# Three fused attention layers and an MLP on one core: another order of the engines' work in each tick

## The edit

On each engine the blocks of one tick are listed in another order, and some one-time jobs (clearing, gates, the ticks of the MLP's parts) move to other ticks. On TensorE, attend's second half of the unit before moves ahead of `scores`, directly behind attend's first half, which ends the tick before; keyed scores' first half then follows scores' first half. In the second half of a tick keyed scores stand ahead of scores. Nothing that is computed changes. Counted by where neighbouring blocks of a unit use another tile, the order before has seven changes a unit and the order after has five. GpSimd's bias sum of a unit moves one tick later and its split of the rest moves ahead of its split of the maximum.

```diff
 TensorE
             for tick in range(FIRST, LAST):
+                if unit(tick - 1):
+                    attend(tick - 1, 1)
                 if unit(tick + 3) and tick + 3 > 0:
                     scores(tick + 3, 0)
-                if unit(tick - 1):
-                    attend(tick - 1, 1)
                 if unit(tick):
                     keyed_scores(tick, 0)
-                g = attention(front(tick, -7))
-                if g is not None:
-                    project_qk(g, 1)
-                if unit(tick - 2):
-                    project_out(tick - 2)
                 if unit(tick + 2):
                     turn_max(tick + 2)
-                if unit(tick - 1):
-                    turn_summed(tick - 1)
...
+                if unit(tick - 2):
+                    project_out(tick - 2)
                 g = front(tick, -9)
                 if g is not None and g > 1:
                     transpose_normed(g, 0)
+                g = attention(front(tick, -7))
+                if g is not None:
+                    project_qk(g, 1)
+                if unit(tick - 1):
+                    turn_summed(tick - 1)
+                if unit(tick):
+                    keyed_scores(tick, 1)
...
                 if unit(tick + 3) and tick + 3 > 0:
                     scores(tick + 3, 1)
-                if unit(tick):
-                    keyed_scores(tick, 1)
 ScalarE
                 if unit(tick):
                     exponentials(tick, 0)
+                g = front(tick, -9)
+                if g is not None:
+                    modulate(g, 0, True)
                 g = attention(front(tick, -7))
                 if g is not None:
                     first_part(g, 1)
-                g = front(tick, -9)
-                if g is not None:
-                    modulate(g, 0, True)
                 g = front(tick, -8, 1)
                 if g is not None:
                     modulate(g, 1, True)
+                g = front(tick, -8, 1)
+                if g is not None:
+                    modulate(g, 1, False)
                 if unit(tick):
                     exponentials(tick, 1)
-                g = front(tick, -9)
-                if g is not None:
-                    modulate(g, 0, False)
...
+                if unit(tick - 1):
+                    attn_with_bias(tick - 1)
+                g = attention(front(tick, -7))
+                if g is not None:
+                    copy_values(g)
+                g = front(tick, -9)
+                if g is not None:
+                    modulate(g, 0, False)
```

More of the change, by code:

```diff
@@ L193, in build @@
         LAST = 57
[L194 to L197, removed]
+        UP_AT = (41, 42, 44, 44, 44, 45, 46, 46, 48, 48, 49, 50, 51, 52, 52, 53)
+        DOWN_AT = (49, 50, 51, 51, 53, 54, 55, 56)
+        GELU_AT = (48, 49, 51)
+        ADD_AT = (50, 52, 52, 52, 53, 53, 53, 54)
         ACT_NORMS = (0,)
@@ L234, in at_tick @@
             uses = []
+            uses += [("max", tick + 2)] * unit(tick + 2)
+            g = front(tick, -8, 1)
+            uses += [("norm", g, 1)] * (g is not None and g > 1)
+            uses += [("gate",)] * (tick == 1)
+            uses += [("proj", tick - 2)] * unit(tick - 2)
+            g = front(tick, -9)
+            uses += [("norm", g, 0)] * (g is not None and g > 1)
             g = attention(front(tick, -7))
             uses += [("k", g)] * (g is not None)
-            uses += [("proj", tick - 2)] * unit(tick - 2)
-            uses += [("max", tick + 2)] * unit(tick + 2)
             uses += [("out", tick - 1)] * unit(tick - 1)
-            uses += [("gate",)] * (tick == 1)
-            g = front(tick, -8, 1)
-            uses += [("norm", g, 1)] * (g is not None and g > 1)
-            g = front(tick, -9)
-            uses += [("norm", g, 0)] * (g is not None and g > 1)
             uses += [("down", n) for n in range(B // 2) if DOWN_AT[n] == tick]
+            g = attention(front(tick, -8))
+            uses += [("q", g)] * (g is not None)
             g = attention(front(tick, -7))
             uses += [("v", g)] * (g is not None)
-            uses += [("late",)] * (tick == 2)
-            g = attention(front(tick, -8))
-            uses += [("q", g)] * (g is not None)
             uses += [("turn", tick - 1)] * unit(tick - 1)
             uses += [("up", n) for n in range(MLP * B // PER) if UP_AT[n] == tick]
+            uses += [("late",)] * (tick == 2)
             uses += [("attn", tick)] * unit(tick)
@@ L377, in _ @@
             for tick in range(FIRST, LAST):
+                g = attention(front(tick, -6))
+                if g is not None:
+                    move_parts(g, 0, True)
+                g = attention(front(tick, -6))
+                if g is not None:
+                    move_parts(g, 1, True)
                 g = attention(front(tick, -4))
@@ L380, in _ @@
                     move_parts(g, 1, False)
-                g = attention(front(tick, -7))
-                if g is not None:
[L383 to L390, removed]
-                if g is not None:
-                    move_parts(g, 1, True)
                 g = attention(front(tick, -8))
@@ L395, in _ @@
                     move_parts(g, 0, False)
+                if unit(tick + 2):
+                    move_max(tick + 2)
                 if 0 <= tick - FIRST - 0 < 7:
                     load_later(tick - FIRST - 0)
+                if tick == 0:
+                    put_gates()
+                if 0 < tick - 0 <= B:
+                    spread_gate(tick - 1)
             for q in range(8):
@@ L590, in _ @@
             for tick in range(FIRST, LAST):
+                if unit(tick - 1):
+                    attend(tick - 1, 1)
                 if unit(tick + 3) and tick + 3 > 0:
                     scores(tick + 3, 0)
-                if unit(tick - 1):
-                    attend(tick - 1, 1)
                 if unit(tick):
                     keyed_scores(tick, 0)
+                if unit(tick + 2):
+                    turn_max(tick + 2)
+                g = front(tick, -8, 1)
+                if g is not None and g > 1:
+                    transpose_normed(g, 1)
+                if tick == 1:
+                    gates()
+                if unit(tick - 2):
+                    project_out(tick - 2)
+                g = front(tick, -9)
+                if g is not None and g > 1:
+                    transpose_normed(g, 0)
                 g = attention(front(tick, -7))
@@ L599, in _ @@
                     project_qk(g, 1)
-                if unit(tick - 2):
-                    project_out(tick - 2)
-                if unit(tick + 2):
-                    turn_max(tick + 2)
                 if unit(tick - 1):
                     turn_summed(tick - 1)
[L606 to L610, removed]
-                g = front(tick, -9)
-                if g is not None and g > 1:
-                    transpose_normed(g, 0)
+                if unit(tick):
+                    keyed_scores(tick, 1)
                 for n in range(B // 2):
@@ L618, in _ @@
                     scores(tick + 3, 1)
-                if unit(tick):
-                    keyed_scores(tick, 1)
+                g = attention(front(tick, -8))
+                if g is not None:
+                    project_qk(g, 0)
                 g = attention(front(tick, -7))
@@ L623, in _ @@
                     project_v(g)
-                if tick == 2:
-                    late_modulations()
-                g = attention(front(tick, -8))
-                if g is not None:
-                    project_qk(g, 0)
                 if unit(tick - 1):
@@ L633, in _ @@
                         mlp_up(n // MLP, n % MLP)
+                if tick == 2:
+                    late_modulations()
                 if unit(tick):
@@ L806, in _ @@
                     modulate(g, 1, True)
+                g = front(tick, -8, 1)
+                if g is not None:
+                    modulate(g, 1, False)
                 if unit(tick):
                     exponentials(tick, 1)
+                if tick in GELU_AT:
+                    activate_hidden(GELU_AT.index(tick))
+                g = front(tick, -10)
+                if g is not None and g > 1:
+                    normalise_act(g, 0)
+                g = attention(front(tick, -8))
+                if g is not None:
+                    first_part(g, 0)
+                if unit(tick - 1):
+                    attn_with_bias(tick - 1)
+                g = attention(front(tick, -7))
+                if g is not None:
+                    copy_values(g)
                 g = front(tick, -9)
@@ L811, in _ @@
                     modulate(g, 0, False)
-                if tick == -1:
+                if tick == -2:
                     clear_values(2)
[L814 to L824, removed]
-                if unit(tick - 1):
[L826 to L829, removed]
                 for n in range(MLP * B // PER):
@@ L1026, in _ @@
                     add_branch(tick - 2)
```

(25 more changed lines are left out.)

## The program it belongs to

```python
xq, xkv = ada_ln(x_q, ...), ada_ln(x_kv, ...)
q, k, v = heads(xq @ Wq + bq), heads(xkv @ Wk + bk), heads(xkv @ Wv + bv)
scores = einsum('bqhd,bkhd->bhqk', q, k) / sqrt(dh)
attn = softmax(scores, axis=-1)
out = einsum('bhqk,bkhd->bqhd', attn, v).reshape(B, Lq, H)
x = x_q + (out @ Wp + bp)
# then self-attention with gate_a, cross-attention without modulation, and
x = x + gate_m[:, None] * (gelu(modulate(ln(x)) @ W_mlp1 + b_mlp1) @ W_mlp2 + b_mlp2)
```

## Where the time went without the edit

| what | value |
|---|---|
| time, median of 3 runs | 300.95 us (300.92 to 301.36) |
| profiled execution | 303.62 us, its span 301.8 us |
| TensorE matmul busy | 257.1 us (85%) |
| ScalarE busy | 221.1 us (73%) |
| VectorE busy | 218.6 us (72%) |
| GpSimd busy | 135.9 us (45%) |

### Profiler output for the unedited kernel

The page is one execution under the profiler, slowest core; times in us unless marked ns, Lnnn a source line. Parts: engine busy times, 40 slices in busy tenths (PEclk is TensorE's granted clock), DMA queues, the critical chain, the costliest instruction groups (busy, mean ns, idle before and its releaser), DMA issues.

```text
span 301.8 us, 10124 instructions
## 1 busy us (share of the span) xinstructions
PE 257.1 (85%) x3811; PEld 169.9 (56%) x3811; DVE 218.6 (72%) x452; ACT 221.1 (73%) x399; POOL 135.9 (45%) x286
## 2 busy tenths in 40 slices
PE   1847677998898898988999899998898999978995
PEld 1533444655565565565565665656655555544875
DVE  7776864988879878797788988889888787322323
ACT  5245394796986968868788687886877879899940
POOL 8410932734446144344483754847338253160500
PEclk9975997999999999999999999999999999999999
DMA  6095965154343544444322343223432200000111
GB/s 201 1 209 157 216 171 149 32 124 122 92 116 104 132 125 99 111 107 110 109 58 75 89 108 108 58 77 89 109 94 61 66 5 4 4 0 2 35 54 52
DMA packets 34223, 27.44 MB, mean 91 GB/s; under 512 B 4904, under 2 KB 33920, under 8 KB 34176
## 3 DMA queue, kind: packets, MB, share of 16 engines
q1 hardware_dynamic: 32678, 25.54, 32.6%
q10 hardware_dynamic: 1498, 1.26, 1.7%
HBM read 6.46 MB, written 1.06 MB: 25 GB/s over the span
## 4 chain that ended last, share of the span: by engine, by line
PE 38%; ACT 17%; DVE 17%; issue 10%; POOL 10%; DMA 3%; SPq 1%; ACTq 1%; POOLq 0%; DVEq 0%
DVE neg_max L932 10%; PE all_ps L469 8%; PE all_ps L534 7%; PE score_ps L495 5%; ACT normed L705 5%; PE keyed_ps L520 4%; PE all_ps L459 3%; ACT probs L739 3%; POOL rstd L1085 3%; PE all_ps L565 3%; POOL parts L1117 3%; PE all_ps L576 2%; ACT parts L719 2%; PE all_ps L545 2%; DVE x_stats L895 2%
## 5 line engine op out<-in xcount | busy, mean ns | idle before, releaser
L932 DVE TENSOR_REDUCE neg_max<-score_ps 128x8 f32<-128x1024 f32 x96 | 116.9, 1218 | 17.9 <-PE score_ps L495 17.8
L739 ACT ACTIVATE probs<-keyed_ps 128x1024 f32<-128x1024 f32 x96 | 98.1, 1022 | 15.5 <-PE keyed_ps L520 15.3
L534 PE MATMUL all_ps<-probs,values 128*32 128x128 f32 x1536 | 61.7, 280 | 0.3 <-ACT probs L739 0.3
L495 PE MATMUL score_ps<-stack_k,stack_q 62*128 62x128 bf16 x768 | 38.8, 221 | 14.5 <-DVE neg_max L932 7.6
L534 PEld LDWEIGHTS all_ps<-probs,values 128*32 128x32 f32 x1536 | 36.5, 109 | 19.3 <-issue 10.8
L495 PEld LDWEIGHTS score_ps<-stack_k,stack_q 62*128 62x128 bf16 x768 | 22.1, 95 | 34.9 <-DVE neg_max L932 20.1
L520 PE MATMUL keyed_ps<-stack_q,stack_k 64*128 64x128 bf16 x768 | 38.1, 219 | 1.9 <-ACT probs L739 1.2
L1102 POOL CAST max_parts<-neg_max 128x16 bf16<-128x16 f32 x48 | 9.7, 203 | 59.6 <-DVE neg_max L932 59.6
L747 ACT ACTIVATE summed<-all_ps 128x256 f32<-128x256 f32 x48 | 18.2, 380 | 20.6 <-PE all_ps L534 20.6
L520 PEld LDWEIGHTS keyed_ps<-stack_q,stack_k 64*128 64x128 bf16 x768 | 22.9, 94 | 14.4 <-issue 9.5
L469 PE MATMUL all_ps<-normed_t,w_qk 128*128 128x512 f32 x48 | 30.6, 733 | 0.0
(11 more groups left out here) (104 smaller groups left out, 404.0 us busy)
## 6 DMA issues: line engine op xcount, KB each, us to landing
stack_q<-parts SPq DMA_DIRECT2D x72, 128.0 KB, 2.5
stack_k<-parts SPq DMA_DIRECT2D x66, 128.0 KB, 2.5
gate<-gate_d SPq DMA_DIRECT2D x16, 128.0 KB, 3.4
stack_q<-max_rows SPq DMA_DIRECT2D x96, 4.0 KB
xs<-in_x_dram SPq DMA_DIRECT2D x4, 256.0 KB, 3.3
cs<-in_ctx_dram SPq DMA_DIRECT2D x4, 256.0 KB, 4.0
out_dram<-xs SPq DMA_DIRECT2D x8, 128.0 KB, 1.8
stack_k<-parts ACTq DMA_DIRECT2D x6, 128.0 KB, 4.0
```

What stands on the lines that cost most here:

```text
L495: mm = pe.matmul(score_ps[:, e, a * T:(a + 1) * T], stack_q[rows, g % STACKS, CP * c + a, cols], stack_k[rows, g % STACKS, CP * c + a, col ...
L534: mm = pe.matmul(ps[QUAD * a:QUAD * (a + 1), c * T:(c + 1) * T], values[:, u // PER % STACKS, u % PER * PAIRS + CP * c + a, 2 * e:2 * e + ...
L739: act.activation(probs[:, n % 3, :], keyed_ps[:, :, :].rearrange("t e n -> t (e n)"), ACT.Exp, scale=float(D) ** -0.5).then_inc(probs_read ...
L932: dve.tensor_reduce(neg_max[:, u % 2, :, CP * c:CP * (c + 1)], score_ps[:, :, :].rearrange("t e (a k) -> t e a k", k=T), AX.X, ALU.max, ne ...
```

## Forecast, written ahead of the run

TensorE was taken to set the pace mid-kernel, busy 58.93 of 65 us. Savings of 9.6 and 7.6 us less 12 us of new waits gave about 5 us saved: 296 us, range 289 to 304.

## Measured

The kernel now needs 3.5% less time.

The changed kernel takes 291.11 us (median of 4 runs, 289.38 to 292.89) beside 301.15 us before. The ratio is 0.9646, 95% interval 0.9607 to 0.9685: faster by 3.5%, 10.0 us by the medians. The profiled execution took 289.38 us with a span of 287.6 us and is thus the fastest of the four; its span is 14.2 us shorter than that of before, whose profiled execution took 303.62 us, 2.5 us above its median. So the profiles lie further apart than the medians, and of the 14.2 us about 4 us are the choice of executions.

What follows compares the result with a forecast made beforehand.

Steps and rivals of the forecast that it cites:

- two changes of tile: On TensorE, two changes less in each of 48 units at 0.10 us a change, saving 9.6 us.
- the scores' wait for the row maximum: On TensorE, scores' 24 waits on the row maximum, 7.6 us, should mostly go as attend's halves move ahead.
- new waits on ScalarE: Keyed scores' and attend's second halves come sooner after their exponentials; estimated cost 0.25 us a unit, 12 us.
- The way to the other side: Modulations delay each exponential; PE waits 0.5 us a unit, 24 us, giving about 308 us; chance of slower 0.24.

## Review

### Why the prediction had the direction right and the size wrong

The forecast was about 5 us saved, 296 us; measured were 10.0 us, 291.11 us. The sum was 9.6 us for two changes of tile and 7.6 us for the scores' wait for the row maximum, less 12 us for new waits on ScalarE. The direction was right, and the failed step is one term of the sum, the new waits.

**The main cause of the outcome** is that TensorE, the busiest engine, does the same matmuls in 12.3 us less (257.1 to 244.8 us busy), while it stands no longer than before (44.7 to 42.8 us). The shorter work comes in the main from two changes of tile less a unit, 11.0 us by the distances. That it is not eaten by waits takes the other engines' new orders. With TensorE's new order alone the kernel took 307.8 us, 2.2% slower than before, so it is not enough that an order costs TensorE less. With GpSimd's new order added it took 300.43 us; the remaining 3.1% came with the new orders of ScalarE, VectorE and the DMA queue and the new ticks of the MLP's parts. With GpSimd's old order put back into the changed kernel about 8 of the 10 us were lost (299.31 us), with ScalarE's about 4 us (295.43 us).

- *Two changes of tile at 0.10 us each, 9.6 us.* Right in mechanism, slightly low. The distances give 0.23 us a unit, 11.0 us, with 0.13 us at attend and 0.10 us at keyed scores. A matmul of four columns added between attend's halves costs 0.23 us more a unit on the scores' tile than on attend's own, with a weight load of the same length, which isolates the price. The Trainium skill, "TensorEngine Tiling (Array Packing)", Key Properties, says that changing the tiling mode, not merely the tile, drains TensorE. The trace agrees in that the change costs: with the own tile the added matmul came with no measurable cost (291.19 against 291.11 us), and with the other TensorE was busy for 10.3 us more. That weight loads stood for 0.20 us ahead of the foreign matmul, and not ahead of the other, fits a drain.
- *The scores no longer wait for the row maximum, 7.6 us.* Right: 1.3 us is left. What that alone is worth in time no run isolates.
- *New waits on ScalarE, 0.25 us in every unit, 12 us.* This step failed. Keyed scores' wait for the exponential rose from 1.2 to 5.6 us and attend's from 0.3 to 0.5 us, 4.6 us together. I had charged each unit, and only 13 waits of 0.43 us on average came. The mechanism holds in the 20 units that have neither four transposes nor the keys' projection between the halves of keyed scores: there the halves start 1.51 us apart, and TensorE stands about 0.4 us, in ten of them for the exponential and in ten already for GpSimd's split of the maximum. In the other 28 units the transposes (0.44 us to the next start) or the projection (0.86 us) cover the exponential but for three waits. All these blocks stood between the halves before the change too, and I did not go through the kinds of tick one by one.
- *Waits that the sum put at nothing.* The value projection's wait for VectorE (4.8 us) and `turn_summed`'s for ScalarE (4.6 us) went; the output projection's for ScalarE grew by 3.8 us, `turn_attn`'s for VectorE by 3.1 us and `turn_max`'s for GpSimd by 3.7 us. That they nearly cancel is luck.
- *Nothing was said of GpSimd.* The sum left out that an engine with 45% of busy time can decide when ScalarE goes on. Its bias sum, asked for one tick too early, waits for a branch sum and holds the reciprocal root behind it, for which ScalarE's normalisation waits. Before, these waits of the bias sum were 29.9 us on GpSimd; after, they are gone. With only that move taken back they were 45.2 us, the output projection's wait for ScalarE rose from 4.0 to 9.6 us, and the kernel took 297.5 us.
- *The way to the other side, 308 us, if ScalarE made TensorE wait 24 us.* With TensorE's order alone the kernel took 307.8 us, but that the numbers meet is luck. Keyed scores' waits were 13.4 us there, not 24, TensorE stood 10.7 us longer in all (44.7 to 55.4 us), and its busy time fell by 6.5 us. That TensorE's new order alone makes it wait for ScalarE is right, in 32 units. In the whole change ScalarE's new order shortens these waits: with its old order put back they are 8.7 us in 22 waits, against 5.6 us in 13. GpSimd's does not on its own: added to TensorE's, it left 12.6 us in 31 waits.

Not settled: what each engine's order is worth does not add up. GpSimd's is worth 0.8% on the kernel before, 2.7% on TensorE's new order and 2.7% at the end; ScalarE's 1.3% at the end. VectorE's and the DMA queue's orders, and the new ticks of the MLP's parts, were not tried alone. TensorE's busy time is no pure count of changes of tile either: with its old order it was 253.2 to 257.1 us in three kernels, with its new one 244.3 to 250.6 us in six, so the other engines' orders move it by some us. And two changes of tile put back at the end cost 4.5 us, not their 10.3 us of TensorE's time, so the figure of 11 us cannot be read as the loss without them: part of it went into time in which TensorE stood anyway.

### What to carry to other kernels

Where several engines run fixed lists against each other, a cheaper order on the busiest engine may pay only if the operands arrive earlier too, as it did here: trace each new wait to the instruction that stands ahead of its producer, also on an engine that is half idle. A wait put early in an engine's list blocks all that follows, so ask for an operand behind the work that does not need it. And go through every kind of tick when a new wait is priced, since what fills the gap differs between them.

### What the runs showed of the hardware

- A change between tiles of 64 x 128, 128 x 32 and 128 x 128 cost TensorE 0.10 to 0.13 us between the blocks here, at a granted clock of 1.00. Two changes around a matmul of four columns cost 0.23 us; the same matmul on the tile in use moved the next block by about 0.02 us (from attend's first half to scores 1.03 us with it, 1.01 us without).
- Ahead of the foreign matmul the weight loads stood for 0.20 us, 9.5 us in 48 units; on the own tile the load ran 0.10 us ahead of its matmul.
- Each half of a change that gains 3.5% was slower by itself, by 2.2% and 1.5%. One GpSimd instruction of 0.45 us a unit, placed a tick earlier, cost 1.7%.
